# Graph layer on one core: ranks and permutation in front of the head fold, last transposed permutation behind a split

## What was changed

In steps 1 to 5 `make_perm(n + 2)` (sums picked, ranks made, then eight comparisons that write the permutation) now runs ahead of `reduce_head(n)`, not behind it. In step 0 the head fold stays where it was. In steps 6 and 7 there is no `make_perm`. In step 7 the eight comparisons of `transpose_perm(7)` run behind `split_low` and `invert`, not ahead of the split. No instruction is added or removed.

```diff
                     free_rows(step, LATE)
-                    transpose_perm(n, side)
+                    if not last:
+                        transpose_perm(n, side)
...
                     split_low(step, rested)
                     if n >= 2:
                         invert(step, n - 2, range(2))
+                    if last:
+                        transpose_perm(n, side)
                     if not last:
                         expand(step, 0, NG)
                         load_flag(n + 1, 1 - side)
                         make_index(step, n + 1, 1 - side)
-                    reduce_head(step, n, side)
                 if not late:
                     make_perm(step, n + 2)
+                if not first:
+                    reduce_head(step, n, side)
                 if first:
                     transpose_perm(n, side)
```

## What the kernel has to compute

```python
mask = A != 0                                  # (8, 1024, 1024)
scores = jnp.where(mask, -jnp.arange(N), -inf)
vals, idx = jax.lax.top_k(scores, 25)
feats = jnp.where(valid[..., None], X[idx], -inf)
agg = feats.max(axis=2)
agg = jnp.where((degree <= 25)[..., None], jnp.maximum(agg, 0.0), agg)
out = relu(concatenate([X, agg], -1) @ W + b)
result = layernorm(X + out)
```

## Baseline

| | |
|---|---|
| median of three runs | 375.31 us |
| profiled execution | 375.61 us, span 373.8 us |
| DVE busy | 298.7 us, 80% |
| PE busy | 273.5 us, 73%, mean granted clock 0.857 of full |
| POOL busy | 250.6 us, 67% |
| POOL, 240 gathers | 248.6 us busy, 1036 ns each; 100.8 us idle before them |
| ACT busy | 218.0 us, 58% |
| chain that ended last | DVE 60%, PE 23%, issue 8% |

### Its profile

One profiled execution on the slowest core, in us unless ns is written; L12 is line 12 of the kernel. 1 busy time (PEld: TensorE's weight loads), 2 busy tenths in 40 slices (PEclk: granted clock), 3 DMA queues, 4 the chain that ended last, 5 costly groups with the idle time before them and its releaser, 6 DMA issues.

```text
span 373.8 us, 7416 instructions
## 1 busy us (share of the span) xinstructions
PE 273.5 (73%) x2632; PEld 180.9 (48%) x2632; DVE 298.7 (80%) x1034; ACT 218.0 (58%) x260; POOL 250.6 (67%) x256
## 2 busy tenths in 40 slices
PE   0579494289719989699639991998559876859890
PEld 0348484267405945297316850496218633525450
DVE  2478888998886898969896888779896888884855
ACT  1398997997991298937895498824811230130502
POOL 2005777887777787777777787778777777777500
PEclk9998778579877967899958997699959989869997
DMA  7998739972792317951894434142412351442502
GB/s 288 409 403 293 256 127 336 362 261 51 244 347 64 109 43 280 341 155 52 266 295 150 107 101 111 51 109 85 128 49 55 104 161 53 113 128 83 142 15 56
DMA packets 34924, 63.39 MB, mean 170 GB/s; under 512 B 4929, under 2 KB 21569, under 8 KB 34882
## 3 DMA queue, kind: packets, MB, share of 16 engines
q1 hardware_dynamic: 19138, 42.87, 32.2%
q0 software_dynamic: 7680, 15.74, 15.4%
q10 hardware_dynamic: 8064, 4.27, 3.9%
HBM read 58.66 MB, written 4.19 MB: 168 GB/s over the span
## 4 chain that ended last, share of the span: by engine, by line
DVE 60%; PE 23%; issue 8%; DMA 3%; ACT 3%; DVEq 2%; SPq 0%
PE bank L540 16%; DVE perm_t L1065 5%; DVE agg L800 5%; DVE stats L1180 4%; DMA raw<-in_adj_t 3%; DVE tops L980 3%; DVE rest L1161 3%; DVE z L1175 3%; DVE lowest L1167 2%; PE bank L563 2%; DVE high L918 2%; DVE perm L960 2%; DVE near L808 2%; DVE near L982 2%; DVE mean_var L1183 1%
## 5 line engine op out<-in xcount | busy, mean ns | idle before, releaser
L384 POOL DMA_INDIRECT rows<-in_table,index x240 | 248.6, 1036 | 100.8 <-issue 60.6
L540 PE MATMUL bank<-perm_t,agg 128*128 128x512 bf16 x128 | 55.6, 434 | 48.1 <-DVE rank L951 37.2
L515 PE MATMUL bank<-bits,perm 128*128 128x128 bf16 x512 | 60.5, 223 | 2.9 <-DVE perm L960 2.9
L516 PE MATMUL bank<-high,perm 128*128 128x128 bf16 x512 | 60.5, 223 | 0.0
L540 PE MATMUL bank<-perm_t,rest 128*128 128x512 bf16 x128 | 55.1, 431 | 0.0
L669 ACT ACTIVATE mask<-raw 128x2048 bf16<-128x2048 int32 x28 | 53.5, 1909 | 1.8 <-ACT z L701 1.8
L540 PE MATMUL bank<-perm_t,lowest 128*128 128x512 bf16 x128 | 54.5, 426 | 0.0
L671 ACT ACTIVATE mask<-mask 128x2048 bf16<-128x2048 bf16 x28 | 53.5, 1910 | 0.9
L515 PEld LDWEIGHTS bank<-bits,perm 128*128 128x128 bf16 x512 | 51.3, 100 | 4.8 <-DVE perm L960 2.8
L516 PEld LDWEIGHTS bank<-high,perm 128*128 128x128 bf16 x512 | 51.3, 100 | 0.1
L540 PEld LDWEIGHTS bank<-perm_t,agg 128*128 128x128 bf16 x128 | 13.8, 108 | 69.4 <-issue 49.4
(11 more groups left out here) (131 smaller groups left out, 523.7 us busy)
## 6 DMA issues: line engine op xcount, KB each, us to landing
raw<-in_adj_t SPq DMA_DIRECT2D x32, 1024.0 KB, 8.1
xt_in<-in_x_t SPq DMA_DIRECT2D x8, 512.0 KB
x_in<-in_x SPq DMA_DIRECT2D x8, 512.0 KB
rows<-in_table,index POOLq DMA_INDIRECT x240, 3.6
out<-z ACTq DMA_DIRECT2D x15, 256.0 KB, 2.7
z<-in_x_first SPq DMA_DIRECT2D x1, 512.0 KB, 11.1
cst<-in_const ACTq DMA_DIRECT2D x1, 324.5 KB, 5.2
out<-z SPq DMA_DIRECT2D x1, 256.0 KB, 2.8
```

The costliest lines, as they stand in the source:

```text
L384: pool.indirect_dma_start(dst, None, table, bass.IndirectOffsetOnAxis(ap=idx, axis=0)).then_inc(done, 16)
L515: nc.tensor.matmul(dst, weights, bits[:, t, :, 0:GB], start=(t == 0), stop=False)
L516: last = nc.tensor.matmul(dst, weights, high[:, t, :], start=False, stop=(t == T - 1))
L540: last = nc.tensor.matmul(aggt_ps[h][:, :], part, turned, start=(r == 0 and k == 0), stop=(complete and r == tiles[-1] and k == 2))
```

## Expected

VectorE, waiting in program order for TensorE, and GpSimd's gathers were taken to bound the kernel; tile 4's fold moving from 357.54 to about 354.0 us, with 16.3 us unchanged behind it, gains 3.5 us: 371.6 us, range 369.6 to 374.4.

## Measured

Faster: a run takes 0.53% less time than it did.

The kernel after takes 372.95 us (median of 20 executions, 371.22 to 376.27), the kernel before beside it 374.97 us (20 executions, 373.68 to 376.64): ratio 0.9947, 95% interval 0.9927 to 0.9967. That is 2.0 us, or 0.53% (0.33 to 0.73%); 3.5 us had been forecast. The profiled execution took 372.82 us.

What follows compares the result with a forecast made beforehand.

Steps and rivals of the forecast that it cites:

- GpSimd is the second limit and caps the gain: Whole kernel: 240 gathers take 248.6 us with 0.30 us gaps, end at 352.13 us, and can't come earlier.
- The sum: End of the kernel: tile 4's fold comes earlier, the 16.3 us behind it stay; gain 3.5 us, time 371.6 us.
- The wait of 4.49 us in the last step goes: Last step, VectorE at 343.89: idle time goes as the transposed permutation (3.38 us) leaves the way to element 6's turning.
- the 332.47 that was to hold both ways: Last step: the head fold waits for its gather at 332.47 us, before and after the change.
- The last pair of rows sets the end: End of the kernel: the last pair is gathered at 352.13 us, lands some 2 us later, and VectorE waits for it.
- the fold of tile 4 goes from 357.54 to 354.0 and takes 3.5 us off: Last step: this fold moves to about 354.0 us, the 16.3 us from there stay, so 3.5 us are gained.
- VectorE loses 2 to 3 us of idle time in each of steps 1 to 5, and is 10 us ahead at the end: Steps 1 to 5: ranks about 5.6 us earlier remove most waits for TensorE; VectorE ends 10 us or more ahead.
- Slots are freed at 113.4 us, just when the gather starts: First changed step: head slots freed about 4.15 us later, at 113.4 us; GpSimd's first gather into them starts at 113.39.
- The loss of 5.5 us: Rival: GpSimd waits at the head's slots or gathers collide, some 5.5 us in all, time 377.3 us; slower given 0.05.

## Looking back

### Why the prediction was right in its direction and too large in its size

**The cause of the measured outcome.** In the last step of the kernel before, VectorE made eight comparisons for the transposed permutation (3.38 us) ahead of the split of element 6 (its maxima cut into three parts), and TensorE's turning of element 6 (the products that bring them back to the old order) waited for that split. The turning then ran from 331.44 to 343.85 us, VectorE idled 4.49 us for it ahead of the second merge (where it takes over the turned second half), and all that follows hung on it. The change moves the comparisons behind the split. With this move alone the kernel took 371.58 us against 374.55 (ratio 0.9905, 0.9874 to 0.9936), so it accounts for the gain. What bounds the gain is GpSimd: its gathers follow one another with gaps of 0.30 us, so the last element's head rows (those of the nodes with the most neighbours) arrive no earlier, and the last head fold (the maxima over them) waits 7.18 us for them, until 333.46. With six gathers of the last element left out, the changed kernel took 369.51 us and the unchanged one 374.87 (ratios 0.9852 and 1.0001 against the kernel before): the gathers bind after the change and not before it.

The span can be read off one place, the linear layer of element 6 in the last step (rows of TensorE; the last column is the span less its end):

| kernel | starts | takes | span | from its end to the end |
|---|---|---|---|---|
| before | 343.69 | 2.10 | 373.8 | 28.0 |
| after | 339.61 | 3.78 | 371.1 | 27.7 |
| last step's move alone | 339.20 | 2.10 | 369.4 | 28.1 |
| steps 1 to 5 alone | 341.65 | 2.05 | 371.9 | 28.2 |
| after, six gathers of the last element left out | 337.90 | 2.05 | 368.2 | 28.3 |
| before, the same six left out | 342.77 | 2.11 | 372.9 | 28.0 |

From before to after the layer starts 4.08 us earlier, takes 1.68 us longer, and what follows is 0.3 us shorter: 4.08 - 1.68 + 0.3 = 2.7 us, the difference of the spans (373.8 - 371.1).

**"GpSimd is the second limit and caps the gain": right.** The two runs with six gathers left out show it. The measured 372.95 us lies in the range of 369.6 to 374.4 us; the gain of 0.53% (0.33 to 0.73%) lies just over 0.5%, so it is not clear of noise that the gain was over 0.5%, to which 0.82 was given. The sum (375.31 - 3.5 = 371.8) is also not quite the 371.6 us stated.

**"The wait of 4.49 us in the last step goes": right.** It is gone, and the merges follow the head fold at 338.89. The head fold before them began at 333.46, though, 1.0 us later than the 332.47 that was to hold both ways.

**"The last pair of rows sets the end; the fold of tile 4 goes from 357.54 to 354.0 and takes 3.5 us off": the wrong gather.** That fold moved to 354.87, but the chain that ended last doesn't pass it, neither after the change nor before it: behind it VectorE still waited for TensorE, 3.19 us before and 3.06 after. With the last step's move alone it stands at 354.90, and that span is 1.7 us shorter than that of the whole change. The binding rows are those of the last element's head (its last gather begins at 330.75). From there the chain goes through the head fold and the merges to TensorE, which is busy for 20.11 of the 21 us from 339 to 360. That the fold of tile 4 moved by 2.67 us and the span by 2.7 is luck: the step of the forecast that failed is the path from the gathers to the end.

**"VectorE loses 2 to 3 us of idle time in each of steps 1 to 5, and is 10 us ahead at the end": too large.** The waits for the turning did go: in the five steps they were 9.9 us before and none after (2.0 us a step, so there were hardly 2 to 3 us to win). But the index of element 2 was written at 104.55 us before and 103.87 after, that of element 7 at 307.98 and 302.75, so five steps became 4.55 us shorter, 0.9 us each. A good part turned into new waits of VectorE: for the keys, 6.65 us in five places, and 0.32 us a step ahead of the second merge. At the last head fold VectorE was ready at 326.28 us, not at 331.72: 5.4 us ahead, not 10. TensorE is now early and waits ahead of its linear layer for VectorE's merges, whose place behind the permutation and the head fold is as before. These waits of TensorE grew from 3.7 to 29.5 us over the whole run, and the products for the keys behind the layer began at a lower clock. A stretch of the kernel after from step 2, where the clock held, and one from step 4 (busy of PE, its weight loads, DVE, ACT, POOL; then the granted clock):

```profile
159.00:168.00 9.00, 8.95 (x155) 8.75 (x156) 7.58 (x30) 4.25 (x7) 6.87 (x8) 1.00 0.55 166
...
237.50:248.30 10.80, 10.67 (x137) 10.55 (x139) 7.71 (x30) 2.26 (x5) 8.36 (x9) 0.77 0.43 102
```

In the first VectorE then waits 0.28 us for the keys, in the second 1.83 us. The other three steps are like the second: 1.76, 1.81 and 0.97 us at a granted clock of 0.76, 0.80 and 0.77. That the clock makes these waits is read from the rows of one execution and was not tested by itself.

**"Slots are freed at 113.4 us, just when the gather starts": right, with a small price.** GpSimd waited 1.00 us instead of 0.30 at 113.50 and at 154.35, 1.4 us in all, and its last gather ended 1.15 us later (353.28 against 352.13). The loss of 5.5 us that would have made the kernel slower did not come.

**What was left out: TensorE's clock.** While VectorE waits for rows, TensorE has nothing to do: the turning ends early, 6.26 us pass, and the linear layer then runs at 1.2 GHz in 3.78 us, not 2.10. The Trainium skill ("TensorE: Matmul & The Clock Gate", Part 1) says that the array's clock is halved while it stands idle and comes back with work; the granted clock of 0.50 in that stretch agrees. With the move in the last step alone TensorE is still turning when the fold ends, and the clock stays at 1.00. The lower clock costs 1.7 us, as much as those two spans differ (371.1 and 369.4). It was read in one profiled execution of each; that it falls in every execution was not measured. The clock was no new cost, however: in the kernel before, the turning of element 6 followed an idle time of 5.37 us, and its first nine products ran at a granted clock of 0.50, in 3.80 us and not the 1.9 us of nine later ones. There too that stood on the chain that ended last. With the change the turning ran at full clock (10.3 us, not 12.4) and the lower clock met the linear layer; the forecast had neither.

**What stays open.** The move in steps 1 to 5 alone (ranks and permutation ahead of the head fold) gave 1.1 us (ratio 0.9974), and in the whole change nothing on top of the last step's move. That it costs something there is likely but not settled: the intervals of the whole (0.9927 to 0.9967) and of the last step's move alone (0.9874 to 0.9936) overlap a little.

### What to carry to other kernels

Two ways to get ahead of the same late arrival do not add up: once the last head fold waits for its rows, only what shortens the chain from those rows to the end, or brings them earlier, still counts. Before a gain is summed up, mark which transfer feeds the chain that will end last: the very last one need not be it when TensorE has a full queue behind an earlier one. And an engine that is made early is not idle for free: TensorE lost 1.7 us of clock for 6 us of waiting. Look for such stretches in the kernel before as well, as a change can remove one and make another.

### What the runs showed of the hardware that was not expected

A gather of 128 rows took 0.94 to 0.96 us of GpSimd's time in 168 of 240 cases in the profile after, with a gap of 0.30 us, and the gathered rows came later than the profile's entry for the gather ends: the last head gather of element 7 ended at 331.70 us and the fold that waited for it began at 333.46, in the kernel before at 330.85 and 332.47. The Trainium skill ("Perfetto Trace Analysis", DMA Instruction — SWDGE (GPSIMD)) says that the end of such an entry is the end of descriptor making, not of the transfer; those 1.6 to 1.8 us agree. So a GpSimd that is 67% busy was full: from 30.6 to 353.3 us it had no gap over 1.00 us between gathers, and but two over 0.32. The total time of the 240 gathers is not a constant either: 248.4 us in the profile after, 251.3 us in the one with steps 1 to 5 alone.
